# A PSUM ring of seven single banks, one bank for the sums over the values, and row maxima of several heads in one matmul

## The chip, the core and the metric

The kernel runs on one NeuronCore of a Trainium2 chip. The metric is the device time of one execution in microseconds (us). Engines are named as in the profile: PE is TensorE (matmuls and transposes, which alone write PSUM), PEld its weight loads, DVE is VectorE, ACT is ScalarE, POOL is GpSimd, SP is SyncE, which here only issues transfers.

## The reference, cut to what matters

```
xn = layernorm(x)                                   # x: 8 batches x 512 rows x 128
q  = rope(xn @ wq);  lat = xn @ w_down              # 16 heads of 8
k  = rope(lat @ wk_up);  v = lat @ wv_up
scores = where(page(col) <= page(row), q k^T / sqrt(8), min)
s  = (softmax(scores) @ v) @ wo
logits = silu(xn @ rw1 + rb1) @ rw2 + rb2           # 8 experts, the best 2 of them per row
eo = silu(xn @ ew1[e] + eb1[e]) @ ew2[e] + eb2[e]
g  = silu(xn + sum over the two best e of w[e] * eo)
out = x + s * g
```

A page is 32 rows. All numbers are 32-bit; the attention operands are kept as a high and a low part in float32r.

## The kernel before, in words

**Attention.** The 8 batches are cut into 4 groups of 4 heads each, 32 groups in all. For a batch the rows are transposed (`x_cols`), projected to q and k twice, once as they are and once with each pair turned (`proj`; the rotary turn is the sum of the two products with the cosine and the sine table), and split into high and low parts (`split`, DVE). SP then stacks the parts of a group into `k_stack` and `q_stack` (`stack`), and four copies of `k_stack`, each with all heads but one blanked, make the keys of four heads (`heads`, L940 on DVE for groups 0 and 1, L798 on ACT for groups 2 and 3).

A group then goes through: **maxima** of the scores of its rows (`max_scores`, L610 on PE, L946 on DVE, six records listed in `MAXIMA`, in which the four row tiles see 128, 256, 384 and 512 keys); their negative, transposed (`neg_max`) and put into `q_stack` by a transfer (`neg`), so that the next matmul gives scores minus maximum; the **scores** themselves in six records (L630, L633, L634), each followed by an exponential on ACT (L807); and in three steps the **sums over the values** (`pv`, L650), which add up in a PSUM bank of their own, `wide`. DVE copies that bank out (`o_copy`, L957). After the fourth group of a batch come `out_rows`, `out_cols`, `project` and the transfer `s_out`.

**Experts.** The routing of all 8 batches is done first (`norm`, `x_cols`, `router`, `logits`, `top_two`, `count`, `ranks`, `places`); it needs the row statistics of batches 1 to 3 and of 4 to 7 (`row_stats`, two blocks on DVE and POOL). POOL scatters the rows by expert (L1129, 64 indirect transfers). Ten bursts of up to four tiles of 256 rows follow (`slots_in`, `layer1`, `layer2`), each with a load of the Silu table and of the Exp table on ACT. POOL gathers the results (L1142, 64 transfers), DVE combines them (`combine`, L1078), ACT applies the last Silu (`gate`, L835), and DVE makes the output of a batch (`result`, L1089 and L1091).

**PSUM.** A core has 8 banks of 512 32-bit numbers per partition. Before, six of them are the ring, used as three pairs: a record takes a whole pair even where `BANKS` says that it needs one bank. The other two are `wide0` and `wide1`, used by the groups in turn, so that a group waits for the copy of the group two before it. A record that PE fills is drained by ACT or DVE, and the next user of the pair waits for that drain (`take`).

**Order.** `agenda` lists every step with a due time (`AT`, in units of one group), a cost and the steps it comes after; `program` walks through the list with one clock per engine and picks for each engine, among its first `LOOK` steps, the one that can start first (`DRIFT` is what a later place in the list costs, `HELD` how much of the ring an engine may hold undrained). What comes out are five fixed orders of steps; each engine runs its own and waits on semaphores. POOL's transfers wait for a count of `pv` steps besides (`AT["scatter"]`, `AT["gather"]`).

The lines of the maxima that the change touches most:

```
width = max(2, i + 1) * P
for k, r in enumerate(heads):
    at = k * 2 * T // len(heads)
    last = mm(ps[:, at // T, at % T:at % T + width], q_stack[0:MAX0, g, i * P:(i + 1) * P],
              k_head[0:MAX0, GH * g + r, 0:width], start=True, stop=True)
```

## Time and profile before

| what | value |
|---|---|
| time, median of 3 runs (lowest to highest) | 584.04 us (580.96 to 585.00) |
| the profiled execution's own time | 584.66 us |
| its span, first to last instruction | 582.9 us |
| outside the span | 1.8 us |
| mean granted TensorE clock | 0.928 of 2.4 GHz |
| busy: PE, PEld, DVE, ACT, POOL | 498.3, 331.0, 387.2, 332.9, 136.1 us |

The profile is that of one execution. A group of instructions shows its busy time, the mean duration of one, and the idle time of its engine just ahead of it with what ended that idle time (`<-`). A busy PE is not a PE at its peak, since the fill and the drain of a matmul count as busy.

### The profile page before, as it was taken

To read this page: it belongs to the slowest core of one execution; us is meant where nothing else is said; L and a number is where in the kernel's file an instruction comes from. 1 tells how busy PE (TensorE), PEld (TensorE's weight loads), DVE (VectorE), ACT (ScalarE), POOL (GpSimd) and SP (SyncE) were. 2 spreads that over 40 slices of the span, in tenths; PEclk is the share of its full clock that TensorE was granted. 3 is DMA by queue.
4 is the path that set the end of the run, shared out by engine and by line. 5 is a ranking of instruction groups with operands and counts; after the bars stand their busy time and mean duration, and the time that the engine had idled before them with its cause. 6 is when DMAs were issued, how large, how long until landed. Compare 5 with 4: busy or idle time off the path is not lost.

```text
span 582.9 us, 9046 instructions
## 1 busy us (share of the span) xinstructions
PE 498.3 (85%) x3223; PEld 331.0 (57%) x3223; DVE 387.2 (66%) x704; ACT 332.9 (57%) x504; POOL 136.1 (23%) x143
## 2 busy tenths in 40 slices
PE   3478898996789879989999999999999886797781
PEld 1255654564456545776777777767755553454451
DVE  4788688776555857446663665546778697686681
ACT  2054775553336535867769577776764743355770
POOL 3002000347563650000000000000001465655420
PEclk9859999899787979999999999999999997898795
DMA  7931325123222233766364633661112225523343
GB/s 183 286 84 75 100 68 134 47 61 97 60 75 56 65 82 81 213 195 195 105 170 126 189 103 110 180 169 53 41 53 62 61 66 151 146 71 110 110 110 90
DMA packets 64676, 64.60 MB, mean 111 GB/s; under 512 B 11096, under 2 KB 48088, under 8 KB 64120
## 3 DMA queue, kind: packets, MB, share of 16 engines
q1 hardware_dynamic: 53616, 47.89, 30.5%
q0 software_dynamic: 4096, 8.40, 5.2%
q10 hardware_dynamic: 6920, 7.74, 4.3%
q8 instruction: 26, 0.43, 0.3%
q14 instruction: 18, 0.15, 0.1%
HBM read 32.27 MB, written 21.24 MB: 92 GB/s over the span
## 4 chain that ended last, share of the span: by engine, by line
PE 68%; DVE 9%; issue 7%; ACT 7%; SPq 4%; DMA 2%; another core or an unknown queue 1%; POOL 1%; ACTq 0%; DVEq 0%; POOLq 0%
PE ring L610 14%; PE wide L650 13%; PE ring L630 11%; PE ring L695 5%; PE ring L705 5%; DVE row_max L946 5%; PE ring L569 4%; ACT probs L807 4%; PE ring L633 3%; PE ring L618 2%; PE ring L634 2%; PE ring L662 2%; PE ring L676 1%; PE ring L560 1%
## 5 line engine op out<-in xcount | busy, mean ns | idle before, releaser
L946 DVE TENSOR_REDUCE row_max<-ring 128x4 f32<-128x512 f32 (+2 forms) x192 | 194.7, 1042 | 107.0 <-PE ring L610 74.7
L807 ACT ACTIVATE probs<-ring 128x768 f32<-128x768 f32 (+1 forms) x192 | 163.8, 880 | 151.1 <-PE ring L630 61.2
L610 PE MATMUL ring<-k_head,q_stack 108*128 108x256 f32 (+2 forms) x512 | 129.9, 375 | 31.3 <-issue 17.1
L1142 POOL DMA_INDIRECT pair_in<-y_rows,place x64 | 62.1, 970 | 277.6 <-PE wide L650 257.1
L610 PEld LDWEIGHTS ring<-k_head,q_stack 108*128 108x128 f32 x512 | 80.3, 205 | 76.5 <-issue 36.6
L630 PE MATMUL ring<-q_stack,k_head 128*128 128x512 f32 (+1 forms) x256 | 85.3, 436 | 10.5 <-issue 7.2
L650 PE MATMUL wide<-probs,v_cols 128*32 128x512 f32 (+3 forms) x1024 | 93.4, 463 | 0.8 <-ACT probs L807 0.8
L1129 POOL DMA_INDIRECT slot_rows<-xn,place x64 | 63.0, 984 | 102.0 <-PE wide L650 78.5
L630 PEld LDWEIGHTS ring<-q_stack,k_head 128*128 128x128 f32 x256 | 45.2, 207 | 36.8 <-issue 22.1
L650 PEld LDWEIGHTS wide<-probs,v_cols 128*32 128x32 f32 x1024 | 24.7, 114 | 34.0 <-issue 23.1
L798 ACT ACTIVATE k_head<-k_stack,hmask 128x512 fp32r<-128x512 f32 x64 | 40.8, 709 | 4.3 <-issue 3.7
L633 PE MATMUL ring<-q_stack,k_head 128*128 128x256 f32 x128 | 36.4, 308 | 6.4 <-ACT probs L807 4.5
L705 PE MATMUL ring<-area,work 128*128 128x128 f32 x312 | 36.6, 275 | 0.0
L633 PEld LDWEIGHTS ring<-q_stack,k_head 128*128 128x128 f32 x128 | 24.0, 188 | 21.9 <-ACT probs L807 8.8
L695 PE MATMUL ring<-slots_t,area 128*128 128x256 f32 x156 | 35.9, 383 | 0.6 <-ACT slots_t L823 0.6
L705 PEld LDWEIGHTS ring<-area,work 128*128 128x128 f32 x312 | 35.7, 192 | 1.2 <-ACT work L829 1.2
L569 PE MATMUL ring<-x_col,w_att 128*128 128x512 f32 x64 | 34.6, 671 | 1.9 <-issue 1.1
L829 ACT ACTIVATE work<-ring,area 128x256 f32<-128x256 f32 x78 | 30.5, 475 | 8.0 <-PE ring L695 7.8
L695 PEld LDWEIGHTS ring<-slots_t,area 128*128 128x128 f32 x156 | 29.1, 190 | 9.4 <-ACT slots_t L823 4.5
L940 DVE TENSOR_SCALAR k_head<-k_stack,hmask 128x512 fp32r<-128x512 f32 x64 | 26.9, 482 | 10.4 <-DMA k_stack<-roped_lo 10.2
L634 PE MATMUL ring<-q_stack,k_head 128*128 128x256 f32 x128 | 33.2, 282 | 0.0
L725 ACT ACT_TABLE_LOAD x25 | 32.1, 1283 | 0.4
(123 smaller groups left out, 474.6 us busy)
## 6 DMA issues: line engine op xcount, KB each, us to landing
area<-w_pack SPq DMA_DIRECT2D x39, 321.0 KB, 3.0
area<-slot_rows SPq DMA_DIRECT2D x39, 128.0 KB, 3.3
y_rows<-work SPq DMA_DIRECT2D x39, 128.0 KB, 2.7
slot_rows<-pair_in ACTq DMA_DIRECT2D x4, 1024.0 KB, 5.2
k_stack<-roped_hi SPq DMA_DIRECT2D x64, 64.0 KB
q_stack<-roped_hi SPq DMA_DIRECT2D x64, 64.0 KB
k_stack<-roped_lo SPq DMA_DIRECT2D x32, 64.0 KB
q_stack<-roped_lo SPq DMA_DIRECT2D x32, 64.0 KB
```

The lines of the kernel that those rows point to most:

```text
L569: last = mm(ps[:, term, :], w_att[:, 2 * which + term, :], x_col[:, b % 2, :], start=True, stop=True)
L610: last = mm(ps[:, at // T, at % T:at % T + width], q_stack[0:MAX0, g, i * P:(i + 1) * P], k_head[0:MAX0, GH * g + r, 0:width], start=True, ...
L630: last = mm(ps[:, r, j * P:T], k_head[:, h, j * P:(j + 1) * P], q_stack[:, g, j * P:T], start=True, stop=True)
L633: mm(ps[:, r, 0:2 * P], k_head[:, h, 3 * P:T], q_stack[:, g, 2 * P:T], start=True, stop=True)
L634: last = mm(ps[:, r, 2 * P:T], k_head[:, h, 2 * P:3 * P], q_stack[:, g, 2 * P:T], start=True, stop=True)
L650: last = mm(wide[g % 2][32 * r:32 * r + 32, dst:T], v_cols[:, tile, GH * g + r, :], probs[:, n % 2, r, src:src + T - dst], start=(tile == ...
L695: last = mm(ps[:, c % 2, f * ROWS:(f + 1) * ROWS], w_ring[:, BURST * (burst % 2) + c, f * P:(f + 1) * P], slots_t[:, c * ROWS:(c + 1) * RO ...
L705: last = mm(ps[:, c % 2, a * E:(a + 1) * E], hidden[:, c, f, a * P:(a + 1) * P], w_ring[:, BURST * (burst % 2) + c, HID + f * E:HID + (f + ...
L807: activation(probs[:, n % 2, 2 * half:2 * half + 2, lo:T], ps[:, :, lo:T], ACT.Exp, scale=SCALE).then_inc(exp_done, 1)
L946: reduce(row_max[:, g, i, heads[0]:heads[-1] + 1], ps[:, :, 0:(i + 1) * P], AX, ALU.max).then_inc(max_done, 1)
L1129: G.indirect_dma_start(slot_rows, bass.IndirectOffsetOnAxis(ap=place[:, which, t:t + 1], axis=0), xn[:, t, :], None).then_inc(scattered, 16)
L1142: G.indirect_dma_start(pair_in[:, b % 2, which, t * E:(t + 1) * E], None, y_rows, bass.IndirectOffsetOnAxis(ap=place[:, which, at:at + 1], ...
```

## The change

- **Ring.** `NBANK` is 7, and a bank is the unit. A record takes one bank or two neighbouring banks (`need`); `spot` picks the place that is free first. The records of one bank are `x_cols`, `values`, `router`, `logits`, `neg_max`, `out_cols`, `project`, now also `ranks` and `layer2` (two tiles of 256 columns in one bank), and the maxima of the first row tile. In the orders that come out, two-bank records mostly use banks 0-1, 2-3 and 4-5, and most one-bank records bank 6.
- **Value sums.** One bank, `wide`. The first `pv` of a group waits for the copy of the group just before it, and that copy is made by ACT instead of DVE (`O_COPY`).
- **Maxima.** One matmul covers as many heads as fit a bank: four heads of 128 keys, two of 256. A group has 11 of these matmuls instead of 16, all of 512 or 384 columns; the first row tile no longer computes 256 keys to use 128.
- **Head copies.** In every group two are made by DVE and two by ACT (`HEADS_BY`), each a step of its own; there are 64 on each engine, as before.
- **Numbers of the order.** `AT`, several costs, `LOOK`/`DRIFT` and `HELD` (now in banks: 7 for ACT, 3 for DVE) are others, so all five orders are.

```diff
-NBANK = 6
+NBANK = 7
-DVE_GROUPS = (0, 1)
+HEADS_BY = (("dve", "dve", "act", "act"),) * NG
-         "out_cols": 1, "project": 1, "ranks": 2, "slots_in": 2, "layer1": 2, "layer2": 2}
+         "out_cols": 1, "project": 1, "ranks": 1, "slots_in": 2, "layer1": 2, "layer2": 1}
-AT = dict(proj=(-0.34, -0.02, 0.42, 1.53, 2.06, 0.31), router=(0.29, 0.09), heads=-1.73, max=-1.46, max_step=0.06, neg=-0.78, pv=0.65,
-          stats=-0.2, route=1.97, scatter=3, burst=(11.41, 1), load=-0.07, gather=23)
-LOOK, DRIFT = 16, 0.1
-HELD = {"act": 3, "dve": 2}
+AT = dict(proj=(-1.86, -1.3, -1.2, -1.42, 1.44, 6.03), router=(-0.86, 0.29), heads=-1.4, max=-1.32, max_step=0.04, neg=-0.54,
+          pv=0.6, stats=-7.81, route=2.25, scatter=4, burst=(13.65, 1.03), load=-4.54, gather=25)
+LOOK, DRIFT = 16, 0.03
+HELD = {"act": 7, "dve": 3}
+O_COPY = "act"
...
+def need(step):
+    return 1 if step[0] == "max" and MAXIMA[step[2] % NM][0] == 0 else BANKS[step[0]]
...
-            k = min((p, i) for i, p in enumerate(pairs) if p is not None)[1]
-            pairs[k], held[step] = None, drain[step]
-            place[step], freed[step], holder[k] = slice(2 * k, 2 * k + BANKS[step[0]]), holder[k], step
+            place[step] = spot(step, t)[2]
+            freed[step] = sorted({holder[i] for i in place[step] if holder[i]})
+            held[step] = drain[step]
...
-        wide = [ctx.enter_context(nc.psum_tensor(f"wide{i}", [P, T], F32)) for i in range(2)]
+        wide = ctx.enter_context(nc.psum_tensor("wide", [P, T], F32))
...
             def max_scores(b, m):
...
-                width = max(2, i + 1) * P
-                for k, r in enumerate(heads):
-                    at = k * 2 * T // len(heads)
-                    last = mm(ps[:, at // T, at % T:at % T + width], q_stack[0:MAX0, g, i * P:(i + 1) * P],
-                              k_head[0:MAX0, GH * g + r, 0:width], start=True, stop=True)
+                width, each = (i + 1) * P, len(heads) // need(("max", b, m))
+                for k in range(need(("max", b, m))):
+                    r = GH * g + heads[k * each]
+                    last = mm(ps[:, k, 0:each * width].rearrange("p (c w) -> p c w", c=each), q_stack[0:MAX0, g, i * P:(i + 1) * P],
+                              k_head[0:MAX0, r:r + each, 0:width], start=True, stop=True)
...
-                if j == 0 and NG * b + g >= 2:
-                    pe.wait_ge(o_done, NG * b + g - 1)
+                if j == 0 and NG * b + g >= 1:
+                    pe.wait_ge(o_done, NG * b + g)
...
+            def o_copy(b, g):
+                act.wait_ge(pv_done, NSTEP * b + 3 * g + 3)
+                if g == 0 and b >= 1:
+                    act.wait_ge(rows_ready, 2 * b)
+                copy(o_cols[:, g, :], wide[:]).then_inc(o_done, 1)
...
-            def o_copy(b, g):
-                dve.wait_ge(pv_done, NSTEP * b + 3 * g + 3)
-                V.tensor_copy(o_cols[:, g, :], wide[g % 2][:]).then_inc(o_done, 1)
```

Three places show how the orders differ. Line numbers in them are those of each kernel: L610, L618, L630, L633/L634, L650 and L946 of before are L632, L640, L652, L655/L656, L672 and L978 of the changed kernel.

**PE, batch 2, from the end of its third group to the start of its fourth.** Before (L610 maxima, L618 negated maxima, L630 scores, L650 value sums, L560 transposed rows):

```order
L610 MATMUL ring<-k_head,q_stack 128x512 x4
L630 MATMUL ring<-q_stack,k_head 128x512 x4
L650 MATMUL wide0<-probs,v_cols 32x256 x4
L650 MATMUL wide0<-probs,v_cols 32x128 x4
L630 MATMUL ring<-q_stack,k_head 128x384 x2
L618 MATMUL ring<-ident,neg_max 8x128 x4
L630 MATMUL ring<-q_stack,k_head 128x384 x2
L650 MATMUL wide1<-probs,v_cols 32x512 x4
L610 MATMUL ring<-k_head,q_stack 128x256 x8
L610 MATMUL ring<-k_head,q_stack 128x384 x2
L560 MATMUL ring<-ident,xn 128x128 x4
L650 MATMUL wide1<-probs,v_cols 32x384 x4
```

Now, at the same place (L590 is the projection of a later batch):

```order
L632 MATMUL ring<-k_head,q_stack 128x384 x2
L652 MATMUL ring<-q_stack,k_head 128x512 x2
L632 MATMUL ring<-k_head,q_stack 128x384 x2
L672 MATMUL wide<-probs,v_cols 32x256 x4
L672 MATMUL wide<-probs,v_cols 32x128 x4
L590 MATMUL ring<-x_col,w_att 128x512 x2
L652 MATMUL ring<-q_stack,k_head 128x512 x2
L632 MATMUL ring<-k_head,q_stack 128x512 x4
L652 MATMUL ring<-q_stack,k_head 128x384 x2
L672 MATMUL wide<-probs,v_cols 32x512 x4
L652 MATMUL ring<-q_stack,k_head 128x384 x2
L655 MATMUL ring<-q_stack,k_head 128x256
```

Maxima and scores, which stood in runs, now mostly take turns, and between the last value sum of one group and the first of the next stand five records instead of three.

**DVE, the start, around the second block of row statistics (`BN_STATS ... x16`).** Before, it stands behind the maxima of the first two groups (L940 head copies, L951/L952 negation):

```order
L940 TENSOR_SCALAR k_head<-k_stack,hmask 128x512 x4
L963 COPY v_cols<-ring 128x64x8
L946 TENSOR_REDUCE row_max<-ring 128x4 x2
L940 TENSOR_SCALAR k_head<-k_stack,hmask 128x512 x4
L946 TENSOR_REDUCE row_max<-ring 128x2 x4
L951 TENSOR_SCALAR neg_max<-row_max 128x4x4
L952 SCALAR_TENSOR_TENSOR neg_max<-row_max,neg_max 128x4x4
L946 TENSOR_REDUCE row_max<-ring 128x4 x2
L946 TENSOR_REDUCE row_max<-ring 128x2 x3
L890 BN_STATS stats<-area 128x6 x16
```

Now it follows the first block at once, and the constants (L910, L911) and the first head copies (L973) stand behind it:

```order
L922 BN_STATS stats<-area 128x6 x16
L926 TENSOR_TENSOR mv<-stats 128x16
L927 TENSOR_TENSOR mv<-stats 128x16
L928 TENSOR_TENSOR mv<-stats 128x16
L929 TENSOR_SCALAR mean<-mv 128x16
L931 TENSOR_SCALAR mean_neg<-mv 128x16
L932 TENSOR_SCALAR mv<-mv 128x16
L933 TENSOR_TENSOR mv<-mv 128x16
L934 SCALAR_TENSOR_TENSOR var_eps<-mv 128x16
L910 CAST q_stack<-rows 32x512 x4
L911 MEMSET v_cols 128x64
L973 TENSOR_SCALAR k_head<-k_stack,hmask 128x512 x4
```

So the statistics of batches 4 to 7 no longer wait for maxima, and the first head copies do wait for all statistics.

**DVE, the end.** Before, when the last `out_rows` (L971, L972) comes, one combination (L1078) and one or two results (L1089, L1091) are left:

```order
L1078 SCALAR_TENSOR_TENSOR xn<-pair_in,pair_w,xn 128x128 x8
L1089 TENSOR_TENSOR area<-area,xn 128x512
L1091 TENSOR_TENSOR area<-area,k_stack 128x512
L957 COPY o_cols<-wide1 128x512
L1089 TENSOR_TENSOR area<-area,xn 128x512
L1091 TENSOR_TENSOR area<-area,k_stack 128x512
L971 RECIPROCAL inv_sum<-ring 128x32
L972 TENSOR_TENSOR o_rows<-ring,inv_sum 128x256
L971 RECIPROCAL inv_sum<-ring 128x32
L972 TENSOR_TENSOR o_rows<-ring,inv_sum 128x256
L1089 TENSOR_TENSOR area<-area,xn 128x512
L1091 TENSOR_TENSOR area<-area,k_stack 128x512
```

Now (L1000/L1001 are `out_rows`, L1107 a combination, L1118/L1120 a result) all eight results and two combinations come after the first half of that `out_rows`:

```order
L1000 RECIPROCAL inv_sum<-ring 128x32
L1001 TENSOR_TENSOR o_rows<-ring,inv_sum 128x256
L1118 TENSOR_TENSOR area<-area,xn 128x512
L1120 TENSOR_TENSOR area<-area,rope_t 128x512
L1000 RECIPROCAL inv_sum<-ring 128x32
L1001 TENSOR_TENSOR o_rows<-ring,inv_sum 128x256
L1118 TENSOR_TENSOR area<-area,xn 128x512
L1120 TENSOR_TENSOR area<-area,rope_t 128x512
L1118 TENSOR_TENSOR area<-area,xn 128x512
L1120 TENSOR_TENSOR area<-area,rope_t 128x512
L1118 TENSOR_TENSOR area<-area,xn 128x512
L1120 TENSOR_TENSOR area<-area,rope_t 128x512
```

Behind this piece stand the combination of batch 6, the results of batches 4, 5 and 6, the combination of batch 7 and its result. On ACT, the gates of batches 0 to 5 and the two table loads around them moved likewise, from the middle of the last batch to behind its last exponential.

## Rows read from the trace of the kernel before

**Rows 1.** Page, part 2: forty slices of the span, the clock granted to TensorE in tenths.

```profile
PEclk9859999899787979999999999999999997898795
```

**Rows 2.** Four stretches: length, busy us (records) of PE, PEld, DVE, ACT, POOL; clock, DMA.

```profile
75.50:237.40 161.90, 140.55 (x898) 84.49 (x899) 115.14 (x196) 83.58 (x112) 62.98 (x64) 0.91 0.30 79
237.40:425.00 187.60, 183.33 (x1287) 138.89 (x1286) 107.19 (x174) 135.54 (x219) 0.00 (x0) 1.00 0.50 138
425.00:565.10 140.10, 119.17 (x800) 70.91 (x800) 106.43 (x194) 79.01 (x108) 62.11 (x64) 0.93 0.35 96
565.10:582.90 17.80, 4.57 (x28) 3.79 (x28) 4.82 (x9) 2.72 (x6) 0.00 (x0) 0.65 0.30 88
```

**Rows 3.** The same stretches, line L957 alone: DVE's busy us and copies.

```profile
75.50:237.40 161.90, 7.59 (x12) 0.91 0.30 79
237.40:425.00 187.60, 6.17 (x9) 1.00 0.50 138
425.00:565.10 140.10, 7.58 (x12) 0.93 0.35 96
```

**Rows 4.** The middle stretch, PE instructions on tile `area` (the expert bursts) alone.

```profile
237.40:425.00 187.60, 82.83 (x546) 1.00 0.50 138
```

**Rows 5.** Page, part 4: the chain that ended last, by engine.

```profile
PE 68%; DVE 9%; issue 7%; ACT 7%; SPq 4%; DMA 2%; another core or an unknown queue 1%; POOL 1%; ACTq 0%; DVEq 0%; POOLq 0%
```

**Rows 6.** Groups by line: PE records of maxima and scores, with PE's idle time before them.

```profile
L610 PE MATMUL ring<-k_head,q_stack 108*128 108x256 f32 (+2 forms) x512 | 129.9, 375 | 31.3 <-issue 17.1 <-ACT probs L807 7.2 <-DVE row_max L946 5.5
...
L630 PE MATMUL ring<-q_stack,k_head 128*128 128x512 f32 (+1 forms) x256 | 85.3, 436 | 10.5 <-issue 7.2 <-ACT probs L807 2.1
...
L633 PE MATMUL ring<-q_stack,k_head 128*128 128x256 f32 x128 | 36.4, 308 | 6.4 <-ACT probs L807 4.5 <-issue 1.1 <-DVE row_max L946 0.9
```

**Rows 7.** Groups by line with shapes kept apart, PE: maxima of 512 and 256 columns, transposes of 128.

```profile
L610 PE MATMUL ring<-k_head,q_stack 108*128 108x512 f32 x128 | 48.5, 481 | 12.5 <-DVE row_max L946 5.0 <-issue 4.2 <-ACT probs L807 2.2
...
L610 PE MATMUL ring<-k_head,q_stack 108*128 108x256 f32 x256 | 46.3, 315 | 9.5 <-issue 8.5 <-DVE row_max L946 0.6 <-ACT rows L788 0.2
...
L618 PE MATMUL ring<-ident,neg_max 128*8 128x128 f32 x128 | 20.3, 283 | 1.7 <-ACT probs L807 0.9 <-DVE neg_max L952 0.7
```

**Rows 8.** Groups by line: the copy of the value sums on DVE, a like copy and the exponentials on ACT.

```profile
L807 ACT ACTIVATE probs<-ring 128x768 f32<-128x768 f32 (+1 forms) x192 | 163.8, 880 | 151.1 <-PE ring L630 61.2 <-PE ring L634 54.8 <-PE ring L610 16.2
...
L957 DVE COPY o_cols<-wide 128x512 f32<-128x512 f32 x32 | 22.0, 687 | 7.2 <-PE wide L650 4.7 <-remote 2.3
...
L812 ACT COPY o_t<-ring 128x512 f32<-128x512 f32 x8 | 4.7, 586 | 7.2 <-PE ring L669 5.2 <-PE ring L610 2.0
```

**Rows 9.** Timeline of the start: statistics on DVE, first maxima, Exp table and exponentials.

```profile
24.47 2.41 DVE L890 BATCH_NORM_STATS2 stats<-area 128x6 f32<-128x128 f32 x12
...
31.50 3.33 PE L610 MATMUL ring<-k_head,q_stack 108*128 108x256 f32 x12 [8.52 <-issue]
...
46.98 3.18 DVE L890 BATCH_NORM_STATS2 stats<-area 128x6 f32<-128x128 f32 x16
...
54.54 1.65 ACT L764 ACTIVATE xn<-area,shift,rstd 128x128 f32<-128x128 f32 x4 [1.56 <-POOL shift L1119]
...
75.53 3.35 ACT L807 ACTIVATE probs<-ring 128x1024 f32<-128x1024 f32 x4 [0.26 <-PE ring L630]
```

**Rows 10.** Timeline of the end: tables on ACT, last value sums, a combination, last result.

```profile
540.92 1.28 ACT L725 ACT_TABLE_LOAD   x1
...
546.85 0.20 ACT L725 ACTIVATE table_out<-table_in 128x1 f32<-128x1 f32 x1
...
561.37 2.31 DVE L1078 SCALAR_TENSOR_TENSOR xn<-pair_in,pair_w,xn 128x128 f32<-128x128 f32 x8 [0.76 <-DMA pair_in<-y_rows,place]
...
564.15 0.86 PE L650 MATMUL wide<-probs,v_cols 128*32 128x256 f32 x16 [0.40 <-ACT probs L807]
...
567.50 0.35 DVE L971 RECIPROCAL inv_sum<-ring 128x32 f32<-128x32 f32 x1
...
578.68 0.69 DVE L1089 TENSOR_TENSOR area<-area,xn 128x512 f32<-128x512 f32 x1 [9.65 <-DMA k_stack<-in_L_attn_x]
```

138 lines of the change are left out of this document (79 added, 59 removed).

## Prediction

> **What bounds the kernel now.** I read the clock slices first, then busy times by stretch, then the chain, then what PE waits for. The clock slices [rows 1] show three parts: a middle at 9 or more throughout, and on both sides slices at 5 to 8. The stretches [rows 2] put numbers on it. From 237.4 to 425 us, where the expert bursts run beside the attention, PE is busy 183.33 of 187.6 us at clock 1.00: PE sets the pace there. In the two outer stretches, attention with scatter or gather, no engine is full (PE 87% and 85%, DVE 71% and 76%, ACT 52% and 56%) and the mean clock is 0.91 and 0.93.
>
> The copies of the value sums count the groups [rows 3]; a copy that starts on a border stands in two rows, so 12, 9 and 11 groups end in the three stretches. That is 161.9/12 = 13.5 us per group, then (187.6 - 82.8)/9 = 11.6 us with the bursts' PE time [rows 4] taken out, then 140.1/11 = 12.7 us. So 11.6 us is the pace when PE never waits, and the outer stretches lose 12 x 1.9 + 11 x 1.1 = 35 us against it. The chain [rows 5] says the same: PE 68%, DVE 9%, ACT 7%.
>
> What the outer stretches lose shows in two ways. PE idles 21.4 + 20.9 = 42.3 us in them [rows 2]. And the clock: a mean of 0.91 is 18% of 161.9 us at 1.2 instead of 2.4 GHz, 0.93 is 14% of 140.1 us, together 49 us; work of PE takes twice as long there, which costs at most half of it, 24.4 us. Part of the idle time is the ring: maxima (L610) that wait for an exponential or a reduction can only be waiting for banks, and so can scores that wait for a reduction or for another exponential. PE's idle time so caused is 7.2 + 5.5 + 2.1 + 4.5 + 0.9 = 20.2 us [rows 6].
>
> **The change part by part.** The sum is made against the profiled execution, 584.66 us (span 582.9 and 1.8 around it), 0.1% from the median of 584.04.
>
> *A. Fewer maxima.* A group's first two row tiles take 8 matmuls of 256 columns, 46.3/256 = 0.181 us each, and will take 3 of 512, 48.5/128 = 0.379 us each [rows 7]: 1.45 against 1.14, 0.31 us less, 9.9 us over 32 groups. In the middle all counts, 9 x 0.31 = 2.8 us; of the other 7.1 I count PE's 68% of the chain, 4.8. Together -7.6. No row shows a matmul whose moving operand jumps from head to head. If each jump cost as much as a matmul of its own, four of 128 columns (20.3/128 = 0.159 us, [rows 7]) and four of 256 make 1.36, only 0.09 us less, -2.9 in all. Ends -2.9 and -9.9; I take the 512 row, since the columns are counted alike.
>
> *B. The start.* The second block of statistics, at 46.98 [rows 9], moves to right behind the first (24.47), so the norms of batches 4 to 7, at 54.54, can begin about 20 us earlier, and the Exp table, which waits for the routers of all batches, is no longer held by them. The first exponentials are at 75.53. But the first maxima (31.50) now wait for both blocks, the constants and the first head copies, 3 to 4 us later, and DVE still has three groups of maxima to reduce before the first scores. Ends 0 and -10; I take half, -5.
>
> *C. The copy of the value sums.* DVE loses 22.0 us; ACT gains 32 x 0.586 = 18.8 us [rows 8]. DVE's 9% of the chain is 52 us on 387 busy us, ACT's 7% is 41 on 333: 0.136 and 0.123 us per busy us. -3.0 + 2.3 = -0.7. Ends -3.0 and +2.3.
>
> *D. The ring.* Before, a group's 13 records each hold one of three pairs. Now 11 hold two banks, for which there are still three places, and two (negated maxima, first maxima), with a batch's other single-bank records, mostly go to the seventh bank. Maxima and scores take turns, so DVE and ACT drain at the same time. I take half of the 20.2 us of ring waits, -10; that is a quarter of the 42.3 us idle, and with it I take a quarter of the clock's 24.4 us, -6. Together -16; ends 0 (the waits only move) and -44.6 (both go whole).
>
> On the clock, the page TensorE: Matmul & The Clock Gate of the Trainium skill (A second HAM failure mode) says that cycling through PSUM banks with short idle times between groups of matmuls makes the clock swing between its two levels and costs throughput. The trace agrees in so far as the outer stretches, which have the idle time, have the lower clock; by that rule the clock's whole 24.4 us could come back with the waits, and D would be -34 instead of -16.
>
> *E. One bank for the value sums.* The first value sum of a group now waits for the copy of the group just before it: 0.586 us on ACT, behind the rest of an exponential (0.88, half is 0.44, [rows 8]) and a signal, some 1.1 us. What covers it are the records that stand between: five at the place shown, two at the fewest, three to thirteen elsewhere, each about half a us. Behind a waiting value sum stand the next scores, and behind those ACT. I take +1; ends 0 and 31 x 1.1 = +34, if nothing covered it.
>
> *F. The end.* The last value sums end at 565.01 and the last result's two steps, 0.69 each, at about 580.1 [rows 10], 15.1 us later, DVE idle 9.65 of them. Now DVE begins its last `out_rows` some 2.5 us after the sums (567.50) and has two halves of that (0.77 each), eight results (1.38 each) and two combinations (2.31 each): 17.2 us, so 19.7, +5 (rounded up for ACT's last gate). Against it, two table loads and six gates go from ACT's queue in the last batch, 540.92 to 547.05 [rows 10], 6.1 us. I set that equal, 0; ends -5 and +5. The last four of the 64 gathers now wait for the last value sum, 4 x 0.97 us on POOL [rows 2]; DVE reaches that combination later than that, so they cost nothing unless the rest of F is wrong.
>
> At nothing: the head copies (64 on each engine as before; half of a group's is ready sooner), `ranks` and `layer2` in one bank (same columns), the stacks that stand ahead of `neg` in SP's queue (the projections they need also come earlier). If a stack is late, the scores of a group wait behind it; that is in rival 2.
>
> Sum: -7.6 - 5 - 0.7 - 16 + 1 + 0 = -28.3, so 556.4, rounded to 556 us.
>
> **The rivals.**
>
> *1. The outer stretches reach PE's pace.* All waits go, and 11.6 - 0.31 = 11.3 us per group holds throughout: 12 x 2.2 + 11 x 1.4 + 2.8, and 5 at the start, are 50 us: 535 us. For it: the other engines have room [rows 2]. Against it: DVE at 71% and 76% stays close to PE, and the orders are fixed, so each late step holds a queue.
>
> *2. The waits only move.* Ring waits turn into waits for DVE, for a stack or for an exponential, and the clock stays. Left are 2.8 us of A in the middle and half of B: 584.66 - 5.3 = 579 us. For it: 17.1 + 7.2 of PE's idle time ahead of L610 and L630 is put down to no bank at all [rows 6].
>
> *3. Slower: the single bank of sums.* If ACT comes to the copies late because exponentials stand ahead of it, and the records between are themselves waiting, two thirds of the 34 us in E are paid, +23, and D gives nothing, since the ring stands while the sum waits. With A and B that is 584.66 + 23 - 12.6 = 595 us. It decides from about 0.6 us per group. For it: ACT gets 18.8 us more work and its exponentials run in blocks. Against: five records of cover where three stood.
>
> This is where a rule speaks against the change: the Trainium skill, Perfetto Trace Analysis (Optimizing Tensor Performance), wants independent matmul groups to rotate through different PSUM banks, so that draining one overlaps the next. Before, the sums did that; the trace shows the drain to be 0.6 to 0.7 us [rows 8]. By the rule alone the time would go toward this rival.
>
> **How the numbers follow.** Forecast 556, with 546 to 568 as its own range: 0.50. Rival 1: 0.18. Rival 2: 0.17. Rival 3: 0.10. Another loss, such as a late queue of SP or F at its bad end with D at zero: 0.05. A measurement of this kernel can tell about 1% from no change, 578 to 590 us. Forecast and rival 1, and some of rival 2, are faster by more than that: 0.73. Most of rival 2 is within 1%: 0.14. Rival 3 and the rest: 0.13. The range goes from 533, rival 1 with A at its full 9.9, to 588, which takes in rival 2 and the mild end of rival 3.
>
> **What would show it.** A: mean busy time of 512-column maxima near 0.38 us, 352 of them, and a middle pace near 11.3. B: second statistics near 27, first exponentials near 70. D: less PE idle time put down to reductions and exponentials ahead of maxima and scores, at best half, and a clock above 0.91 and 0.93 on both sides. E: little PE idle time put down to the copy on ACT. F: about 20 us from the last value sums to the last result. I am wrong if the outer pace stays at 13.5 and 12.7 with ring waits gone (rival 2), or PE waits for copies by more than 0.6 us a group (rival 3).

## The result, and the profile after

| | before | after | forecast |
|---|---|---|---|
| time, median of 10 runs (lowest to highest), us | 584.52 (580.96 to 589.08) | 573.52 (568.91 to 578.43) | 556 (533 to 588) |
| ratio to before, 95% interval | | 0.979 (0.975 to 0.983) | 0.952 |
| profiled execution: time, span, us | 584.66, 582.9 | 573.59, 571.8 | |
| mean granted clock | 0.928 | 0.934 | |

The change is faster by 2.1%, 11 us. The forecast had the direction and sized the gain at 28.

The page after, part 2 (GpSimd's busy tenths and TensorE's clock, forty slices of the span) and part 4 (the chain by engine):

```profile
POOL 3040000066665660000000000000000255556670
PEclk9959999999999979899999999999999977897775
...
PE 70%; DVE 9%; issue 6%; another core or an unknown queue 5%; ACT 5%; DMA 2%; SPq 1%; POOL 1%; ACTq 0%; DVEq 0%; POOLq 0%
```

Against [rows 1] the clock is better on the left and worse on the right, where GpSimd gathers. In the chain, "another core or an unknown queue" went from 1% [rows 5] to 5%: time in which the chain waits for something whose release no record shows.

The groups are counted by the copies of the value sums. The windows after (length, busy us and records of PE, PEld, DVE, ACT, POOL, clock, DMA) run from about the first exponential to copy 12, from there to copy 24 (beside the expert bursts), to copy 32 (the last), and to the end:

```profile
69.00:222.40 153.40, 130.47 (x852) 75.30 (x851) 108.15 (x185) 90.13 (x126) 62.67 (x64) 0.98 0.28 75
222.40:435.50 213.10, 208.58 (x1447) 154.19 (x1448) 123.96 (x199) 161.17 (x259) 0.00 (x0) 0.99 0.50 136
435.50:545.80 110.30, 87.63 (x554) 52.77 (x554) 66.03 (x127) 58.43 (x80) 53.75 (x57) 0.86 0.33 91
545.80:571.80 26.00, 5.15 (x28) 4.22 (x28) 16.37 (x36) 9.00 (x16) 8.02 (x8) 0.59 0.47 134
```

and the two of before that end at its copies 24 and 32 (the first and the last are in [rows 2]):

```profile
237.40:458.80 221.40, 215.33 (x1506) 157.49 (x1504) 132.57 (x210) 155.60 (x246) 5.73 (x6) 1.00 0.46 125
458.80:565.10 106.30, 87.17 (x580) 52.31 (x580) 81.05 (x159) 58.94 (x81) 56.38 (x58) 0.90 0.39 108
```

In the table the same for this and later kernels, from the starts of the copies in each timeline. "Without" means without GpSimd's 128 indirect transfers (below); the other names are those of the experiments.

| us | to the first copy | copies 1 to 12 | 12 to 24 | 24 to 32 | to the end | span |
|---|---|---|---|---|---|---|
| before | 83.6 | 153.8 | 221.5 | 106.2 | 17.8 | 582.9 |
| after | 77.1 | 145.3 | 213.1 | 110.3 | 26.0 | 571.8 |
| before, without | 85.2 | 129.1 | 219.6 | 89.6 | 17.0 | 540.5 |
| after, without | 75.1 | 120.5 | 211.8 | 81.4 | 21.9 | 510.7 |
| after_gather24 | 76.4 | 141.4 | 211.2 | 117.1 | 17.1 | 563.2 |
| after_chunk2 | 76.3 | 124.0 | 223.7 | 108.9 | 24.7 | 557.4 |
| the same, without | 77.0 | 120.9 | 215.6 | 90.2 | 16.6 | 520.2 |
| after_chunk2_pause | 76.9 | 121.8 | 220.3 | 105.9 | 24.9 | 549.8 |
| after_rush | 76.1 | 199.9 | 211.7 | 139.6 | 22.8 | 650.1 |

The change gains 6.5, 8.5 and 8.4 us up to copy 24 and gives 4.1 and 8.2 back behind it, so the whole shortfall lies there. What PE waits for on the lines of [rows 6] (the last row is ACT's copy of the value sums):

```profile
L632 PE MATMUL ring<-k_head,q_stack 108*128 108x512 f32 (+1 forms) x352 | 121.4, 428 | 17.0 <-ACT probs L829 6.0 <-issue 5.5 <-DVE row_max L978 5.2
...
L652 PE MATMUL ring<-q_stack,k_head 128*128 128x512 f32 (+1 forms) x256 | 79.9, 414 | 20.0 <-issue 7.1 <-DVE row_max L978 5.5 <-DMA q_stack<-rows 5.0
...
L655 PE MATMUL ring<-q_stack,k_head 128*128 128x256 f32 x128 | 40.8, 341 | 2.8 <-issue 1.2 <-ACT probs L829 0.9 <-DVE o_rows L1001 0.4
...
L836 ACT COPY o_cols<-wide 128x512 f32<-128x512 f32 x32 | 18.7, 586 | 31.3 <-remote 18.9 <-PE wide L672 12.3
```

A row shows only the three longest waits; the fourth behind L652 stands in the list of waits (us in all, times, longest):

```profile
PE ring L652 <- ACT probs L829: 2.1, 5, 0.6
```

Counted as before, the ring waits are 6.0 + 5.2 + 5.5 + 2.1 + 0.9 = 19.7 us instead of 20.2: they have hardly shrunk. The row of L836 is new: ACT sits idle for 18.9 us ahead of copies of the value sums until "remote", a release with no record. One such place in the timeline after (start, duration, engine, what; in brackets the idle time ahead and what ended it):

```profile
456.58 0.86 PE L672 MATMUL wide<-probs,v_cols 128*32 128x256 f32 x16
457.17 0.95 POOL L1171 DMA_INDIRECT pair_in<-y_rows,place  x1 [0.30 <-issue]
...
458.42 0.94 POOL L1171 DMA_INDIRECT pair_in<-y_rows,place  x1 [0.30 <-issue]
...
459.62 0.62 PE L632 MATMUL ring<-k_head,q_stack 108*128 108x512 f32 x2
459.67 0.94 POOL L1171 DMA_INDIRECT pair_in<-y_rows,place  x1 [0.31 <-issue]
462.17 1.16 SPq L504 DMA_DIRECT2D k_stack<-roped_hi  x2
462.18 0.59 ACT L836 COPY o_cols<-wide 128x512 f32<-128x512 f32 x1 [5.04 <-remote]
462.22 1.23 DVE L978 TENSOR_REDUCE row_max<-ring 128x2 f32<-128x1024 f32 x1 [3.02 <-remote]
462.42 0.94 POOL L1171 DMA_INDIRECT pair_in<-y_rows,place  x1 [1.81 <-remote]
```

The value sums end at 457.44, yet SP, ACT, DVE and POOL, which all wait for PE, start within 0.25 us of each other at 462.2. PE ran on with other records until 460.24 and then idled too, since what it needed next had to come from the engines that waited. Below, this is called a held signal. The Trainium skill, Perfetto Trace Analysis (Per-engine timelines), says that PE's signal is pushed only when PSUM has acknowledged the writes, behind the end that the profile shows, and has to propagate before others see it. Here the copy starts 4.7 us behind that end (which for a matmul is modelled); in a run with pauses between the transfers (below) such a copy starts 0.06 us behind it. Whether the writes or the signal behind them are held, the records do not show.

The kernel before had such places too. Its timeline near 483 us:

```profile
482.89 0.28 PE L634 MATMUL ring<-q_stack,k_head 128*128 128x256 f32 x1
...
486.25 0.81 ACT L807 ACTIVATE probs<-ring 128x768 f32<-128x768 f32 x1 [3.87 <-remote]
...
487.11 1.43 PE L610 MATMUL ring<-k_head,q_stack 108*128 108x384 f32 x3 [3.94 <-ACT probs L807]
```

The scores end at 483.17; ACT hears of it at 486.25; PE, whose next maxima need the bank that ACT drains, idles 3.94 us, and the row puts that down to the exponential. So a held signal can be booked as a wait for the ring: this one place makes up 3.9 of the 7.2 us put down to exponentials in the first of [rows 6].

### The profile page after: what moved, and what is told of

Same layout as the page of the kernel before. It is cut to its first block, busy times and chain, and to the rows that moved or that the text cites. A ratio compares the mean times of both kernels' runs of the same rounds, so it can differ in the third digit from the quotient of the medians.

```text
span 571.8 us, 8829 instructions
## 1 busy us (share of the span) xinstructions
PE 476.7 (83%) x3063; PEld 314.9 (55%) x3063; DVE 364.4 (64%) x672; ACT 350.0 (61%) x537; POOL 135.8 (24%) x143
## 4 chain that ended last, share of the span: by engine, by line
PE 70%; DVE 9%; issue 6%; another core or an unknown queue 5%; ACT 5%; DMA 2%; SPq 1%; POOL 1%; ACTq 0%; DVEq 0%; POOLq 0%
PE ring L632 14%; PE wide L672 12%; PE ring L652 9%; PE ring L717 6%; PE ring L727 6%; PE ring L590 6%; ACT probs L829 3%; PE ring L655 3%; DVE row_max L978 3%; PE ring L640 2%; PE ring L656 2%; PE ring L684 2%; DMA q_stack<-rows 2%; PE ring L708 2%
## 5 line engine op out<-in xcount | busy, mean ns | idle before, releaser
L978 DVE TENSOR_REDUCE row_max<-ring 128x4 f32<-128x512 f32 (+2 forms) x192 | 195.3, 1041 | 102.0 <-PE ring L632 70.9
L632 PE MATMUL ring<-k_head,q_stack 108*128 108x512 f32 (+1 forms) x352 | 121.4, 428 | 17.0 <-ACT probs L829 6.0
L672 PE MATMUL wide<-probs,v_cols 128*32 128x512 f32 (+3 forms) x1024 | 93.2, 460 | 8.3 <-ACT probs L829 6.6
L652 PE MATMUL ring<-q_stack,k_head 128*128 128x512 f32 (+1 forms) x256 | 79.9, 414 | 20.0 <-issue 7.1
L632 PEld LDWEIGHTS ring<-k_head,q_stack 108*128 108x128 f32 x352 | 59.3, 198 | 49.4 <-issue 22.0
L652 PEld LDWEIGHTS ring<-q_stack,k_head 128*128 128x128 f32 x256 | 45.5, 200 | 44.6 <-issue 17.5
L672 PEld LDWEIGHTS wide<-probs,v_cols 128*32 128x32 f32 x1024 | 24.1, 111 | 42.7 <-issue 29.2
L821 ACT ACTIVATE k_head<-k_stack,hmask 128x512 fp32r<-128x512 f32 x64 | 44.0, 714 | 0.4 <-issue 0.4
L655 PE MATMUL ring<-q_stack,k_head 128*128 128x256 f32 x128 | 40.8, 341 | 2.8 <-issue 1.2
L949 DVE TENSOR_TENSOR rope_t<-ring,turn 128x1024 f32<-128x1024 f32 x16 | 19.6, 1224 | 34.8 <-PE ring L590 28.0
L655 PEld LDWEIGHTS ring<-q_stack,k_head 128*128 128x128 f32 x128 | 24.8, 194 | 30.0 <-ACT probs L829 13.1
L861 ACT ACTIVATE work<-ring,area 128x256 f32<-128x256 f32 x78 | 30.7, 475 | 12.3 <-PE ring L717 12.3
L836 ACT COPY o_cols<-wide 128x512 f32<-128x512 f32 x32 | 18.7, 586 | 31.3 <-remote 18.9
L727 PEld LDWEIGHTS ring<-area,work 128*128 128x128 f32 x312 | 36.9, 192 | 1.6 <-issue 0.8
L590 PE MATMUL ring<-x_col,w_att 128*128 128x512 f32 x64 | 37.1, 710 | 0.7 <-ACT x_col L792 0.7
L656 PE MATMUL ring<-q_stack,k_head 128*128 128x256 f32 x128 | 34.0, 287 | 0.0
```

Of the source, the lines that this page charges most:

```text
L590: last = mm(ps[:, term, :], w_att[:, 2 * which + term, :], x_col[:, b % 2, :], start=True, stop=True)
L632: last = mm(ps[:, k, 0:each * width].rearrange("p (c w) -> p c w", c=each), q_stack[0:MAX0, g, i * P:(i + 1) * P], k_head[0:MAX0, r:r + ea ...
L652: last = mm(ps[:, r, j * P:T], k_head[:, h, j * P:(j + 1) * P], q_stack[:, g, j * P:T], start=True, stop=True)
L655: mm(ps[:, r, 0:2 * P], k_head[:, h, 3 * P:T], q_stack[:, g, 2 * P:T], start=True, stop=True)
L656: last = mm(ps[:, r, 2 * P:T], k_head[:, h, 2 * P:3 * P], q_stack[:, g, 2 * P:T], start=True, stop=True)
L672: last = mm(wide[32 * r:32 * r + 32, dst:T], v_cols[:, tile, GH * g + r, :], probs[:, n % 2, r, src:src + T - dst], start=(tile == 0), sto ...
```

## The experiments

**1. Is it GpSimd's transfers?** The 128 indirect transfers are left out, and what waited for them waits for the value sums that released them; the same edit to both kernels.

```diff
-                for t, which in (divmod(k, 2) for k in chunk_of(c)):
-                    G.indirect_dma_start(slot_rows, bass.IndirectOffsetOnAxis(ap=place[:, which, t:t + 1], axis=0),
-                                         xn[:, t, :], None).then_inc(scattered, 16)
...
-                    sp.wait_ge(scattered, 16 * 2 * BT)
+                    sp.wait_ge(pv_done, 3 * AT["scatter"] + NCHUNK)
```

> Leaves out the 64 scatters and 64 gathers of rows on GpSimd (the experts then work on zero rows, and the combination on whatever the pair buffers hold); every wait on them becomes a wait for the count of value sums that released them. Theory S (signals): in the outer stretches PE's signals reach the other engines late while GpSimd's indirect transfers run, and each such stall is followed by a time at the lower clock; no order and no ring can take that away. Then without the transfers no stall of over 2 us is left between the first copy of the value sums and the last, the clock is 0.97 or more on both sides, copies 24 to 32 take about 100 us instead of 110, copies 1 to 12 about 138 instead of 145, and the tail loses the 12.9 us wait of its output rows: in all 20 to 28 us less than the changed kernel, 545 to 553 us. Theory R (ring and order): the waits come from the ring and the fixed orders, the transfers are innocent: copies 24 to 32 and 1 to 12 within 3 us of the changed kernel; only the tail is shorter, 565 to 570 us.

> The kernel before with the same left out as in the run above (64 scatters, 64 gathers). Theory S: it gains too, 10 to 20 us, as its stalls go (two of over 3 us, three of over 2 us, with the low clock behind them), and what the change is then worth without the transfers, this run against the one above, is more than the 11 us measured with them, 15 to 28. Theory R: it stays within 5 us of 584, and the change is worth about what it was worth with them, 8 to 14 us.

Measured: 513.01 and 541.05 us. Theory S, more strongly than it said: the transfers cost the changed kernel 573.5 - 513.0 = 60.5 us and the kernel before, 583.3 in that comparison, 42.3. (The kernel before, run again beside each experiment, came out between 581.2 and 584.3 us, so a difference across experiments is good to some 3 us.) Without the transfers the change is worth 541.05 - 513.01 = 28.0 us, and it is ahead in every stretch but the end (table). No wait in either trace is put down to "remote" any more. With the transfers, such waits add up to 32.1 us over all engines in the kernel before and to 78.9 in the changed one; these are idle times that ended with a held signal, not the lateness of the signals alone. The clock of the kernel before without transfers, with its old ring, by the page:

```profile
PEclk9858999899999999999999999999999999999897
```

Its windows from the first exponential to copy 12 and from copy 24 to 32:

```profile
77.00:214.30 137.30, 130.46 (x899) 79.14 (x899) 114.39 (x196) 83.29 (x112) 0.00 (x0) 0.98 0.26 63
...
433.90:523.50 89.60, 80.77 (x580) 48.87 (x578) 79.88 (x157) 58.95 (x81) 0.00 (x0) 0.98 0.31 86
```

And what its PE waits for, by line:

```profile
L610 PE MATMUL ring<-k_head,q_stack 108*128 108x256 f32 (+2 forms) x512 | 124.2, 362 | 15.7 <-issue 7.5 <-ACT probs L807 3.1 <-DVE row_max L946 3.0
...
L630 PE MATMUL ring<-q_stack,k_head 128*128 128x512 f32 (+1 forms) x256 | 80.7, 415 | 6.0 <-ACT probs L807 2.3 <-DMA q_stack<-rows 2.3 <-ACT o_t L812 0.3
L633 PE MATMUL ring<-q_stack,k_head 128*128 128x256 f32 x128 | 36.0, 304 | 1.9 <-ACT probs L807 1.3 <-DVE row_max L946 0.6
```

So in the kernel before 0.91 and 0.90 become 0.98 with the ring unchanged, and the ring waits fall from 20.2 to 3.1 + 3.0 + 2.3 + 1.3 + 0.6 = 10.3 us. In the changed kernel without transfers:

```profile
L632 PE MATMUL ring<-k_head,q_stack 108*128 108x512 f32 (+1 forms) x352 | 116.5, 413 | 3.0 <-DVE row_max L978 1.1 <-ACT probs L829 1.0 <-DVE rope_t L949 0.8
...
L652 PE MATMUL ring<-q_stack,k_head 128*128 128x512 f32 (+1 forms) x256 | 75.6, 395 | 8.1 <-DMA q_stack<-rows 3.6 <-ACT probs L829 2.9 <-DVE row_max L978 1.3
```

that is 1.1 + 1.0 + 2.9 + 1.3 = 6.3: of the waits that are the ring's own, the change takes 4 us.

**2. Any transfer, or the indirect form?**

```diff
-                    G.indirect_dma_start(slot_rows, bass.IndirectOffsetOnAxis(ap=place[:, which, t:t + 1], axis=0),
-                                         xn[:, t, :], None).then_inc(scattered, 16)
+                    k = 2 * t + which
+                    G.dma_start(slot_rows[P * k:P * k + P, :], xn[:, t, :]).then_inc(scattered, 16)
```

> The changed kernel with GpSimd's 128 transfers as plain ones: same queue, same bytes, same order and same counts on the semaphores, but each moves 128 rows that lie together, so the sorting of rows by expert is left out and the experts work on rows in token order. Theory S1 (it is the indirect form, with an index for each row, that holds PE's signals): few holds are left, and it comes near the run without transfers, 515 to 540 us. Theory S2 (any transfer that GpSimd issues while PE signals does it): holds and time stay, 565 to 580 us.

Measured: 516.57 us, S1. The same 8.4 MB through the same queue cost 3.6 us instead of 60.5, with no "remote" wait, though they too follow one another in threes. The run does not part the index from the scattered rows that it leads to. GpSimd is busy less with each as well; the scatters by line, plain:

```profile
L1159 POOL DMA_DIRECT2D slot_rows<-xn x64 | 35.4, 558 | 117.6 <-PE wide L672 117.6
```

and indirect, in the changed kernel:

```profile
L1158 POOL DMA_INDIRECT slot_rows<-xn,place x64 | 62.7, 979 | 115.8 <-PE wide L672 88.8 <-issue 14.9 <-remote 12.1
```

The Trainium skill, SBUF — State Buffer (Who interferes with whom), says that a DMA never contends with a compute engine. The plain transfers bear that out, and the indirect ones too as far as an instruction's own length goes (with them the exponentials on ACT take 883 ns on average and the reductions on DVE 1041, without them 882 and 1042). The signals between the engines are another matter, and there the measurement decides: 60.5 us.

**3. What the ring is worth.** The five orders of the changed kernel, replayed with three pairs of banks (`replay` gives every record one of the pairs 0-1, 2-3, 4-5 in place of `spot`); then with the transfers left out.

```diff
 ORDER, PLACE, FREED, DONE = program()
+PLACE, FREED = replay(True)
```

> The changed kernel's five orders, with the ring of the kernel before: every record holds one of three pairs of banks (banks 0-1, 2-3, 4-5), the seventh bank is not used. Which pair is used follows from the costs of the order, in the same way as before. If term D was right in kind, the ring is worth 5 to 16 us in these orders: 578 to 590 us. Rival (the waits only move; the gain is not the ring's): within 3 us of the changed kernel, 570 to 577 us.

> The changed kernel's orders with three pairs of banks, and GpSimd's transfers left out as before (both from earlier runs). With the transfers the pairs cost 34 us. If the ring's worth stands by itself, it is 20 to 35 us here too: 533 to 548 us against 513. If the ring is mostly worth something because it lets engines ride over held signals, it is under 12 us here: 513 to 525.

Measured: 607.12 us, 34 more than the changed kernel, and 554.87, 42 more than without transfers. In these orders the seven single banks carry more than all of the gain, with held signals or without. But these orders were made for that ring: with pairs they are 23 us slower than the kernel before, whose orders were made for pairs. So 34 is not what the ring alone brought.

**4. The single bank of value sums.**

```diff
-        ring = ctx.enter_context(nc.psum_tensor("ring", [P, NBANK, T], F32))
+        ring = ctx.enter_context(nc.psum_tensor("ring", [P, 6, T], F32))
...
-                if j == 0 and NG * b + g >= 1:
-                    pe.wait_ge(o_done, NG * b + g)
+                if j == 0 and NG * b + g >= 2:
+                    pe.wait_ge(o_done, NG * b + g - 1)
```

> The changed kernel's orders with two banks for the value sums in turn, as before (the first sum of a group waits for the copy of the group two before it), and so a ring of six single banks. Theory E2: the single bank makes held signals dear, because the copy of the sums, which waits for a held signal on ACT, stands between the sums of one group and the next. Then what the indirect transfers cost (the changed kernel 60 us) falls to 45 or less here, measured against the run below. Rival: the cost of the transfers is the same, 55 to 65 us, and the time moves only by what the seventh ring bank is worth.

> The same with GpSimd's 128 transfers left out. It gives the worth of the seventh ring bank against the second bank of sums with no held signal: if the ring counts in pairs above all, within 5 us of 513; if the seventh bank itself carries the gain, 525 to 545 (three pairs gave 555).

Measured: 598.38 and 543.43 us, so the transfers cost 55 us here: the rival, at its edge. About 5 of the 60 at most can be laid to the single bank, and the bank is worth 25 to 30 us more in the ring than as a second bank of sums.

**5. Two parts alone, on the kernel before.** First A, the merged maxima with the old ring and orders.

```diff
-                width = max(2, i + 1) * P
-                for k, r in enumerate(heads):
+                width, parts = (i + 1) * P, 1 if i == 0 else 2
+                for k in range(parts):
```

> Part A alone: the kernel before with the merged maxima (one matmul for four heads of 128 keys, two of 256 keys), its ring, its orders and all else as they were. Forecast of A: 7.6 us less, 576 to 577; ends 2.9 less (if a jump from head to head costs as much as a matmul of its own) and 9.9 less. Rival: the ring waits hide it outside the middle, 2 to 4 us less (580 to 582). In the trace: 352 matmuls on the line of the maxima instead of 512, those of 512 columns near 0.38 us each, and about 10 us less busy time of PE on them.

Measured: 574.56 us, ratio 0.989 (0.985 to 0.994): 6.3 us less, with an interval from 3.7 to 8.9: the forecast of 7.6 lies inside, and of the rival's 2 to 4 only the edge. Where it falls was not as forecast: in the one trace, copies 1 to 12 took 149.7 and 24 to 32 took 101.2 us, 4 and 5 less, and 12 to 24 took 221.9, nothing less.

Then B, the earlier statistics.

```diff
-          stats=-0.2, route=1.97, scatter=3, burst=(11.41, 1), load=-0.07, gather=23)
+          stats=-7.81, route=1.97, scatter=3, burst=(11.41, 1), load=-0.07, gather=23)
```

> Part B alone: the kernel before with the due time of the second block of row statistics moved to behind the first; the orders change only among the first 25 steps of an engine. Forecast of B: 5 us less at the start (first copy of the value sums at 77 to 79 instead of 83.6) and in all, 579; ends 0 and 10. Rival: the start gains, but the first groups wait for something else and it is used up by the twelfth copy: within 2 us of 584.

Measured: 583.44 us, ratio 0.998 (0.994 to 1.003): nothing. The rows of ACT at the start (norm of batch 4, Exp table, first exponentials):

```profile
34.01 1.65 ACT L764 ACTIVATE xn<-area,shift,rstd 128x128 f32<-128x128 f32 x4 [0.19 <-POOL shift L1119]
...
76.29 1.28 ACT L725 ACT_TABLE_LOAD   x1
```

The norm of batch 4 comes at 34.0 instead of 54.5 [rows 9], 20 us earlier as the prediction said, but the table that was to follow is no earlier than before (73.77 in its timeline). The routers ahead of it take turns with maxima on PE, and ACT ends the last of them at about 76.3. The changed kernel loads the table at 67.71. Its first copy, at 77.1, comes at 79.9 when the ring has six single banks (4) and at 82.4 with three pairs (3): what the start gains hangs on the ring.

**6. The end.**

```diff
-          pv=0.6, stats=-7.81, route=2.25, scatter=4, burst=(13.65, 1.03), load=-4.54, gather=25)
+          pv=0.6, stats=-7.81, route=2.25, scatter=4, burst=(13.65, 1.03), load=-4.54, gather=24)
```

> One number changed: the gathers are released one group earlier (24 instead of 25). All five orders are then the same up to the end of the seventh batch; in the last batch the two table loads, six gates, and most results and combinations stand ahead of the last value sums, as in the kernel before. Theory F (the order of the end costs): from the last copy of the value sums to the end it takes 17 to 20 us instead of 26.0, the time from copy 28 to 32 grows by at most 3, so 4 to 8 us less than the changed kernel, 565 to 570 us. Rival: what the tail gives back, the tables and gates cost ahead of the last value sums (6.1 us in the kernel before): within 3 us. Rival S: the gathers themselves, wherever they are released, delay the signals near them, and the tail stays over 23 us.

Measured: 568.39 us, ratio to before 0.975 (0.968 to 0.982), against 0.979 of the changed kernel: the intervals overlap. The stretch to the end is 8.9 us shorter and copies 24 to 32 take 6.8 more. The expected trade stands in both columns; what is left of it is 2 to 5 us. In the changed kernel the end has held signals too (L684 transposes the last sums, whose halves the two `out_rows` take):

```profile
546.43 1.97 PE L684 MATMUL ring<-ident,o_cols 128*128 128x128 f32 x16 [1.20 <-ACT o_cols L836]
...
550.08 0.36 DVE L1000 RECIPROCAL inv_sum<-ring 128x32 f32<-128x32 f32 x1 [12.93 <-remote]
...
554.59 1.37 POOL L1171 DMA_INDIRECT pair_in<-y_rows,place  x1 [0.30 <-issue]
554.59 1.11 PE L691 MATMUL ring<-ident,o_rows 128*128 128x128 f32 x4 [6.19 <-issue]
...
567.64 0.69 DVE L1118 TENSOR_TENSOR area<-area,xn 128x512 f32<-128x512 f32 x1 [0.69 <-ACT xn L867]
```

Most of DVE's 12.93 us of idle time is a wait for PE's work, as the transposes of both halves end only at 548.40. DVE begins the first half 1.7 us after that end. It is ready for the second after one result, idles for 1.50 us more until "remote", and begins it at 553.72, 5.3 us after that end.

**7. What a transfer's cost goes by.** First without pacing: the first scatter and the first gather wait for value sums, the rest follow as fast as GpSimd goes.

```diff
-                pool.wait_ge(pv_done, 3 * AT["scatter"] + c + 1)
+                pool.wait_ge(pv_done, 3 * AT["scatter"] + 1)
```

> The changed kernel, but only the first scatter and the first gather wait for a count of value sums; the others follow one another as fast as GpSimd issues them (1.25 us apart instead of three for each step of value sums). If each indirect transfer costs a fixed 0.4 us or more, the time stays within 6 us of the changed kernel. If the cost goes by the time over which transfers are spread (105 us now, 80 then), it is 10 to 15 us less, 558 to 564. If dense transfers hold signals without a break, it is slower, 580 or more.

> The same with the gathers released one group earlier (24), so that the end has the order of the kernel before. If the two add, 3 to 6 us less than the run above; if gathers that are done early free the end altogether, 8 or more.

Measured: 652.27 and 654.83 us. The same transfers cost 139 instead of 60 us when nothing parts them; gathers released a group earlier, for which 3 to 6 us less were expected, gave nothing. The page of the first (PE, GpSimd, clock):

```profile
PE   3479989810212999989999999999999566558621
...
POOL 3030000677771000000000000000000624624630
PEclk9679999955555999999999999999999867858955
```

The 64 scatters run from 116 to 198 us, 1.26 us apart. In the five slices from 130 to 211 us PE is at 0 to 2 tenths and at its lower level of 1.2 GHz (tenth 5). So a fixed price for each transfer is refuted. Then the same three for each step, each released by a count of PE's records:

```diff
+                    if (2 * t + which) % CHUNK:
+                        pool.wait_ge(slot_full, turn_of(3 * AT["scatter"] + c + 1, (2 * t + which) % CHUNK))
```

> The changed kernel with the same three transfers of GpSimd for each step of value sums, but the second and third wait for a count of records that PE has filled (a third and two thirds of the way to the next step), so that no transfer follows another before PE has signalled again. Theory P (signals of PE get through in the pauses between transfers, so what costs is the run of transfers without a pause): signals held for over 2 us become rare, and of the 60 us that the transfers cost 20 to 40 come back: 535 to 555 us. Rival F (each transfer costs a fixed time, 0.4 us, and the run without pacing was slow for another reason, such as transfers that queue): within 6 us of the changed kernel.

> The kernel before with the same pacing. Theory P: of the 42 us that the transfers cost it, 15 to 28 come back: 556 to 569 us; and the change is then worth more than with runs of three, 15 to 25 us. Rival F: within 6 us of 584, and the change is worth 8 to 14.

> The pacing of the first of these runs, with the gathers released one group earlier (24), so that the end has the order of the kernel before. Theory P: another 3 to 6 us less than the first, 530 to 552; this would be the best version here.

Measured: 567.56 (ratio 0.975, 0.970 to 0.980), 589.35 and 573.91 us. A miss: of three kernels one is the same as before the pacing within the intervals (0.975 to 0.983 without it), and two are slower, by about 1% each. By the starts of the transfers the runs were not broken: up to six scatters and ten gathers still stand 1.25 us apart. The release is itself a signal of PE; when a held one comes through, several waits pass at once. The edit did not test what it was made for.

Two for each step instead of three does part them (runs of two to four in the scatter):

```diff
-CHUNK = 3
+CHUNK = 2
...
-          pv=0.6, stats=-7.81, route=2.25, scatter=4, burst=(13.65, 1.03), load=-4.54, gather=25)
+          pv=0.6, stats=-7.81, route=2.25, scatter=3, burst=(13.65, 1.03), load=-4.54, gather=22)
```

> The changed kernel with two transfers for each step of value sums instead of three, scatter and gather released from group 3 and 22 on so that they still end in time; the orders come out a little different. Theory P: runs of two hold signals for less than runs of three; the gain lies between the changed kernel and the evenly paced one, 550 to 568 us, less what the new orders lose (about 4 us by the planned times of the order). Rival F: 572 to 580 us.

> The kernel with two transfers for each step, GpSimd's 128 transfers left out. It gives what the transfers cost in those orders: 556.0 less this time. Theory F (0.4 us or more for each of 128): 50 us or more, so 506 or less. Theory P (the run without a pause decides): the scatter has runs of two to four, the gather begins with twelve and ends with sixteen, so 20 to 40 us, this run at 516 to 536, and nearly all of it in the gather.

Measured: 556.02 us (ratio 0.956, 0.950 to 0.962), and 521.43 without the transfers, so they cost 34.6 us instead of 60.5. Copies 1 to 12, which some 50 of the scatters run beside, take 124.0 us against 120.9 without; the gathers begin with a run of twelve and end with one of ten, and copies 24 to 32 take 108.9 us against 90.2. At last a pause of GpSimd's own after each transfer:

```diff
+            def pause():
+                G.memset(rest[:], 0.0).then_inc(pool_step, 1)
```

> The kernel with two transfers for each step, and a pause of about 0.5 us on GpSimd (a write of 576 zeros for each partition to a tile that nothing reads) after each transfer, so that two transfers are never closer than 1.75 us instead of 1.25. Theory P: a run without a pause no longer exists; held signals over 2 us go, and the gather stretch (copies 24 to 32, 108.9 us) shortens by 5 to 20 us: 538 to 552 us. Theory G (what counts is how many transfers there are for each us, at an average of 2.0 us each in both): within 5 us of 556.

Measured: 550.79 us (ratio 0.946, 0.941 to 0.951), the best version here. The time hardly tells P from G (5.2 us less; the gather stretch shortened by 3.0 us where P expected 5 to 20), but the trace does: no wait is put down to "remote" (31 us without the pause), with the same number of transfers over the same time (64 gathers in 125 us in both). The scatter, in its timeline:

```profile
151.39 0.96 POOL L1166 DMA_INDIRECT slot_rows<-xn,place  x1 [0.28 <-POOL rest L1154]
...
152.15 0.86 PE L673 MATMUL wide<-probs,v_cols 128*32 128x256 f32 x16
152.35 0.59 POOL L1154 MEMSET rest<- 128x576 f32 x1
...
153.07 0.59 ACT L837 COPY o_cols<-wide 128x512 f32<-128x512 f32 x1 [1.20 <-PE wide L673]
...
153.22 0.96 POOL L1166 DMA_INDIRECT slot_rows<-xn,place  x1 [0.28 <-POOL rest L1154]
```

The sums end at 153.01 and the copy starts at 153.07. Copies 1 to 12 take 121.8 us, 0.9 more than with no transfers at all. Nearly all of the 29.4 us that the transfers still cost stands behind copy 12, and there the data are late, not the signals: DVE waits 35.0 us for gathered rows in its combinations, with maxima queued behind them, as here:

```profile
445.62 2.31 DVE L1108 SCALAR_TENSOR_TENSOR xn<-pair_in,pair_w,xn 128x128 f32<-128x128 f32 x8 [6.44 <-DMA pair_in<-y_rows,place]
...
448.29 1.02 PE L641 MATMUL ring<-ident,neg_max 128*8 128x128 f32 x4 [6.90 <-DVE neg_max L986]
```

An order that lets the combinations come later was not tried.

## Why the prediction missed the size

By the table the kernel gained 23.4 us up to copy 24 and lost 12.3 behind it, where the forecast had gains of A and D and nothing lost at the end. Without the transfers the same two stretches gain 8.2 and lose 4.9 us, 3.3 in all. The difference, 15.6 us, is nearly the whole way from the 28.0 us that the change is worth without transfers to the 11 that it is worth with them: gathers hold the changed kernel up more than the kernel before.

- **What bounds it.** Right that PE's idle time and the clock make the outer stretches slow; wrong in whose they are. The prediction named the stretches "attention with scatter or gather" and then priced the attention's ring. GpSimd's 62.98 and 62.11 us [rows 2] stand in just the stretches with the lower clock, "remote" stands in [rows 8], the unknown queue in [rows 5]: they were read past, and no term of the sum has the transfers in it.
- **A**, -7.6: held. 6.3 us alone; 352 matmuls, and 81.7/224 = 0.365 us for one of 512 columns against 0.379 counted. That it gains in full in the middle did not hold (nothing there in the run of A alone).
- **B**, -5: the start did gain 6.5 us, but B alone is worth nothing. Its chain from the norms to the table missed that the routers between them wait their turn.
- **C**, -0.7: not tried alone.
- **D**, -16: the step that failed. It took idle time put down to exponentials and reductions for the ring's, and the clock loss for a consequence of it. About half of the 20.2 us goes when the transfers go (10.3 left), and so does nearly all of the clock loss, with the old ring in place. With the transfers in place the ring waits stayed, at 19.7. On the left D came out about as priced: 8.5 us gained with A's share, and in this trace the clock rose to 0.98 although the transfers cost as much there as before (24.8 and 24.7 us), so the clock of that side was not theirs alone. On the right nothing came: 4.1 us lost, the clock at 0.86. The clock rule of the Trainium skill that was weighed there (TensorE: Matmul & The Clock Gate, A second HAM failure mode) would have made D larger still; the kernel before runs at 0.98 in its outer stretches with the same cycling through the same banks, so here the cycling alone did not lower it.
- **E**, +1: held. PE's and PEld's idle time put down to the copy is at most 3 us (1.2, 1.5 and 0.3 by line), and a second bank of sums would take about 5 us off the transfers' cost.
- **F**, 0: the loss was right in kind. Without the transfers the stretch to the end grows from 17.0 to 21.9 us, the 5 that were forecast; with them by 8.2, as the last signals are held as well (experiment 6). The 5 us that tables and gates were to give back ahead of the last sums did not come: copies 28 to 32 took 55.3 us instead of 45.8, and without the transfers 39.5 instead of 39.8.
- **The rivals.** The time lies nearest to the second (the waits only move, 579), but by luck of the sum: its picture of unchanged waits fits the ring waits, not the 8.5 us gained on the left. That without the transfers the change is worth 28.0 us, the size of the forecast, is no proof of the forecast's terms either: B is zero, the end costs 5, and the ring and its orders bring more than D said.
- **Open.** Why the gather costs the changed kernel more than the one before (28.9 and 4.1 us in the last two stretches against 16.6 and 0.8): with two banks of sums it is still 26.6 and 3.4, so the single bank explains about 3 of the 15.6 us, and the order of the end shifts cost between the two stretches. What in the chip delays PE's signals while indirect transfers run is open too: the runs show when, not how.

## What to carry to other kernels

Before a wait is priced, lay the busy slices of every engine beside the clock's, and look for "remote" releasers: a stall at whose end all engines start at once, as at 462.2 us, belongs to none of them, and a wait for a drain behind it is only its echo. Leave the suspect out in one run of the kernel before; that costs less than any argument, and gives the gain that is there to be had. Where GpSimd's indirect transfers run beside work that passes signals at every step, part them by a pause that does not itself hang on those signals.

## What the runs showed that was not expected

A signal of TensorE reached the other engines nearly 5 us late (4.7 at the place shown) while GpSimd's indirect transfers followed one another 1.25 us apart, and over 10 us late when none of 64 was parted from the next: in after_rush PE's last record ends at 154.37, and ACT, idle for 12.46 us until "remote", starts at 165.56. With the transfers 1.8 us apart, no such wait is left. 128 of them cost 60.5 us mostly in runs of three and more, 139 us unparted and 34.6 us mostly in pairs; the same bytes as plain transfers cost 3.6 us.
